# Token rows gathered whole and laid out by transfers within SBUF, token numbers as single bfloat16 values

### What does this kernel compute?

```python
# B, T, D, F, E = 8, 1024, 512, 1024, 16; N = B*T = 8192; C = N // E = 512
xprev = concatenate([cond[:, None, :], x[:, :-1]], axis=1)
xk = x + (xprev - x) * time_maa_k
xr = x + (xprev - x) * time_maa_r
e_idx = token_ids.reshape(N) * 5099 % E
onehot = (e_idx[:, None] == arange(E)[None, :])
pos = take_along_axis(cumsum(onehot, axis=0), e_idx[:, None], axis=1)[:, 0] - 1
slot = where(pos < C, e_idx * C + pos, E * C)          # over capacity: dropped
expert_in = zeros((E * C + 1, D)).at[slot].set(xk.reshape(N, D))[:E * C].reshape(E, C, D)
h = square(relu(einsum('ecd,edf->ecf', expert_in, w_key)))
expert_out = einsum('ecf,efd->ecd', h, w_value)
y = concatenate([expert_out.reshape(E * C, D), zeros((1, D))])[slot].reshape(B, T, D)
r = sigmoid(einsum('btd,ed->bte', xr, w_recept))
out = x + r * y
```

### What was edited?

The four quarters of a token lie behind one another in `pairs`, so a token is one row of 4 KB. Four gathers now fetch an expert's 512 tokens as whole rows into a buffer of their own (`rows_first` for expert 0, `rows_next` for the others). SyncE then moves them, in 16 transfers within SBUF of 32 partitions by 4 KB (four runs of 1 KB each) to the layout that the transposes read. `pair` has one buffer instead of two. The layout for an expert stands in the same queue as the weights, ahead of the sixth of the eight weight chunks of the expert before it. The list of tokens is used as it comes out of `invert`: no `spread`, no `row_pair`. The number of a token (0 to 8191) is put into the top 16 bits of a float, so one bfloat16 value carries it and `invert` has 64 columns in place of 128; the number is read back by a shift and a subtraction. The constants `ident`, `lane` and `select` go.

```diff
-    PE_COUNT, PE_DROP, PE_INVERT, PE_SPREAD = 12, 22, 41, 44
+    EXP_BASE = 63
+    TOKEN_SHIFT = 23 - (J.bit_length() - 1)
+    TOKEN_BASE = EXP_BASE * J
+    PE_COUNT, PE_DROP, PE_INVERT = 12, 22, 40
...
-        pair_odd = sb("pair_odd", [P, SB, 2 * DQ], F32)
+        rows_next = sb("rows_next", [P, ST, 2 * D], F32)
...
-        pair_even = sb("pair_even", [P, SB, 2 * DQ], F32)
+        pair = sb("pair", [P, SB, 2 * DQ], F32)
...
+        token_pairs = pairs.rearrange("(n q) c -> n (q c)", q=Q)
...
+            def lay_out(e):
+                if e > 0:
+                    sp.wait_ge(s_block, 2 * KD * e)
+                for t in range(ST):
+                    sp.wait_ge(s_fetch[t], 16 * (e + 1))
+                for b in range(Q):
+                    for q in range(Q):
+                        sp.dma_start(pair[q * BLOCK:(q + 1) * BLOCK, b:SB:Q, :],
+                                     token_rows(e)[b * BLOCK:(b + 1) * BLOCK, :,
+                                                   q * 2 * DQ:(q + 1) * 2 * DQ]).then_inc(s_pair, 16)
...
+                if g == LAY_OUT_FIRST:
+                    lay_out(0)
                 store_gates(g)
+            lay_out(1)
             for n in range(RAW_SLOTS + KD, E * NCH):
+                if n % NCH == RAW_SLOTS + 2 and n > NCH:
+                    if n // NCH + 1 < E:
+                        lay_out(n // NCH + 1)
                 load_weight(n)
...
-            def gather_pairs(e):
-                if e >= 2:
-                    pool.wait_ge(s_block, 2 * KD * (e - 1))
-                for i in range(SB):
-                    a = e * SB + i
-                    pool.indirect_dma_start(pair[e % 2][:, i, :], None, pairs,
-                                            bass.IndirectOffsetOnAxis(row_pair[:, a:a + 1], 0)).then_inc(
-                                                s_pair[e % 2], 16)
+            def gather_rows(e):
+                if e == 1:
+                    pool.wait_ge(s_mix, G * KD)
+                if e > 0:
+                    pool.wait_ge(s_pair, 16 * SB * e)
+                for t in range(ST):
+                    gather(token_pairs, e, t, row_tok, token_rows(e)[:, t, :], s_fetch[t])
...
                 step(dve.tensor_tensor(oh_a[:, :, :, :], by_group(a_b[:, :], A),
                                        each_group(index_b[:, 0:A, :], JG), ALU.is_equal))
                 yield
-                step(dve.tensor_scalar(oh_aw[:, :, 0, :, :], oh_a[:, :, :, :], lane[:, 0:1], None,
-                                       ALU.mult), False)
-                yield
-                dve.tensor_tensor(oh_aw[:, :, 1, :, :], oh_a[:, :, :, :], by_group(index_j[:, :], A),
+                step(dve.tensor_scalar(token_bits[:, :], token_bits[:, :], TOKEN_SHIFT, None,
+                                       ALU.logical_shift_left))
+                step(dve.tensor_copy(token_b[:, :], token_bits[:, :].bitcast(F32)))
+                dve.tensor_tensor(oh_aw[:, :, :, :], oh_a[:, :, :, :], by_group(token_b[:, :], A),
                                   ALU.mult).then_inc(s_oh, 1)
...
-                dve.wait_ge(s_spread, 1)
-                dve.tensor_scalar(row_pair[:, :].rearrange("p (a b) -> p b a", b=Q),
-                                  tok_ps[:, :].rearrange("p (b a) -> p b a", b=Q), float(Q),
-                                  quarter[:, 0:1], ALU.mult, ALU.add).then_inc(s_rows, 1)
+                dve.tensor_scalar(row_tok[:, :], tok_i[:, :], -TOKEN_BASE, None, ALU.add).then_inc(s_rows, 1)
...
                 if c == 0:
-                    dve.wait_ge(s_pair[e % 2], 16 * SB * (e // 2 + 1))
+                    dve.wait_ge(s_pair, 16 * SB * (e + 1))
...
-                    mm = pe.matmul(inv_ps[:, 0:2 * A], oh_b[:, jg, :, i],
-                                   oh_aw[:, jg, :, :, i].rearrange("p h a -> p (h a)"),
+                    mm = pe.matmul(inv_ps[:, :], oh_b[:, jg, :, i], oh_aw[:, jg, :, i],
                                    start=(j == 0), stop=(j == J - 1))
                 mm.then_inc(s_inv, 1)
-
-            def spread():
-
-                pe.wait_ge(s_tok, 1)
-                for b in range(Q):
-                    mm = pe.matmul(tok_ps[:, b * A:(b + 1) * A],
-                                   select[:, b, :, :].rearrange("p q r -> p (q r)"), tok_f[:, :],
-                                   start=True, stop=True)
-                mm.then_inc(s_spread, 1)
```

More of the change, by code:

```diff
@@ L69, in moe_token_shift @@
     NCH = KD + KF // FPC
-    N_CONST = 8
-    PE_COUNT, PE_DROP, PE_INVERT, PE_SPREAD = 12, 22, 41, 44
-    DVE_ROUTE = (6, 8, 14, 16, 18, 19, 24, 25, 26, 28, 29, 30, 32, 33, 34, 36, 37, 42, 45)
+    N_CONST = 6
+    EXP_BASE = 63
+    TOKEN_SHIFT = 23 - (J.bit_length() - 1)
+    TOKEN_BASE = EXP_BASE * J
+    PE_COUNT, PE_DROP, PE_INVERT = 12, 22, 40
+    DVE_ROUTE = (6, 8, 14, 16, 18, 19, 24, 25, 26, 28, 29, 30, 32, 33, 34, 36, 41)
     HALF = C // 2
@@ L82, in moe_token_shift @@
     FIRST_XK = (60, 61, 62, 63)
+    LAY_OUT_FIRST = 12
     FIRST_KEY = (46, 49, 52, 55)
@@ L93, in sem @@
             return ctx.enter_context(nc.semaphore(name))
-        ident = sb("ident", [P, P], F32)
         maar = sb("maar", [P, KD], F32)
@@ L102, in moe_token_shift @@
         row_tok = sb("row_tok", [P, A], I32)
-        row_pair = sb("row_pair", [P, E * SB], I32)
         raw = sb("raw", [P, RAW_SLOTS, CHUNK], F32)
@@ L147, in moe_token_shift @@
             index_b = rt("index_b", [P, P, JB], BF16)
-            index_j = rt("index_j", [P, J], BF16)
+            token_bits = rt("token_bits", [P, J], I32)
+            token_b = rt("token_b", [P, J], BF16)
             oh_b = rt("oh_b", [P, JG, P, JB], BF16)
             oh_a = rt("oh_a", [P, JG, A, JB], BF16)
-            oh_aw = rt("oh_aw", [P, JG, 2, A, JB], BF16)
+            oh_aw = rt("oh_aw", [P, JG, A, JB], BF16)
             b_b = rt("b_b", [P, J], BF16)
@@ L166, in moe_token_shift @@
             empty_excl = rt("empty_excl", [P, E])
-            lane = rt("lane", [P, 1])
             slot_pos = rt("slot_pos", [P, ST])
[L169 to L174, removed]
+            tok_i = rt("tok_i", [P, A], I32)
             zeros = rt("zeros", [P, P + C], BF16)
@@ L180, in moe_token_shift, with token_rows @@
         xrow = sb("xrow", [P, ST, D], F32)
-        pair_even = sb("pair_even", [P, SB, 2 * DQ], F32)
+        pair = sb("pair", [P, SB, 2 * DQ], F32)
         prev_t = sb("prev_t", [P, 2, C], F32)
         cur_t = sb("cur_t", [P, 2, C], F32)
+        with ExitStack() as first:
+            rows_first = first.enter_context(nc.sbuf_tensor("rows_first", [P, ST, 2 * D], F32))
         xk_hi = sb("xk_hi", [P, KD, C], F32R)
         xk_lo = sb("xk_lo", [P, KD, C], F32R)
-        pair = [pair_even, pair_odd]
+        token_pairs = pairs.rearrange("(n q) c -> n (q c)", q=Q)
+        def token_rows(e):
+            return rows_first if e == 0 else rows_next
         group_gate = [gate, wr_raw]
@@ L194, in moe_token_shift @@
         drop_ps = rt_bank[:, 2 * E:2 * E + 1]
-        inv_ps = rt_bank[:, P:P + 2 * A]
-        tok_ps = rt_bank[:, 2 * P:2 * P + Q * A]
+        inv_ps = rt_bank[:, P:P + A]
         s_ids = sem("s_ids")
@@ L215, in moe_token_shift @@
         s_cur = [sem(f"s_cur{t}") for t in range(ST)]
-        s_pair = [sem(f"s_pair{b}") for b in range(2)]
+        s_fetch = [sem(f"s_fetch{t}") for t in range(ST)]
+        s_pair = sem("s_pair")
         s_gat = [sem(f"s_gat{t}") for t in range(ST)]
@@ L220, in moe_token_shift @@
         s_zero = sem("s_zero")
-        s_ident = sem("s_ident")
         s_table = sem("s_table")
@@ L230, in moe_token_shift @@
         s_inv = sem("s_inv")
-        s_tok = sem("s_tok")
-        s_spread = sem("s_spread")
         s_rows = sem("s_rows")
@@ L329, in _ @@
             small_ints = {"allow_small_or_imprecise_dtypes": True}
[L330 to L333, removed]
             pool.iota(residue[:, :], [[unhash, E]], base=0, channel_multiplier=0).then_inc(s_table, 1)
@@ L341, in _ @@
             pool.memset(segment[:, :, :], 1.0).then_inc(s_zero, 1)
-            pool.wait_ge(s_zero, 2)
+            pool.wait_ge(s_zero, 1)
             pool.memset(segment[:, :, 0:1], 0.0).then_inc(s_table, 1)
@@ L345, in _ @@
             pool.memset(ones[:, :], 1.0).then_inc(s_const, 1)
-            pool.wait_ge(s_zero, 3)
+            pool.wait_ge(s_zero, 2)
             pool.affine_select(out=tri[:, :], in_=tri[:, :], compare_op=ALU.is_gt, fill=0.0,
@@ L352, in _ @@
             pool.memset(wide["ones_j"][:, :], 1.0).then_inc(s_const, 1)
-            pool.iota(lane[:, :], [[0, 1]], base=0, channel_multiplier=1,
-                      **small_ints).then_inc(s_const, 1)
-            pool.iota(lane_i[:, :], [[0, 1]], base=0, channel_multiplier=1).then_inc(s_const, 1)
             pool.iota(slot_pos[:, :], [[P, ST]], base=0, channel_multiplier=1,
                       **small_ints).then_inc(s_const, 1)
-            pool.iota(index_j[:, :], [[1, J]], base=0, channel_multiplier=0,
```

(24 more changed lines are left out.)

### What did one profiled run look like?

How to read it: one execution, slowest core, us unless ns; L and a number is a source line. 1 busy time by engine, 2 the same in 40 slices (tenths; PEclk the granted TensorE clock), 3 DMA queues, 4 the chain that set the end, 5 groups by cost and what they waited for, 6 DMA issues and landing times.

```text
span 889.5 us, 10818 instructions
## 1 busy us (share of the span) xinstructions
PE 881.5 (99%) x3923; PEld 726.4 (82%) x3923; DVE 732.6 (82%) x1018; ACT 417.3 (47%) x645; POOL 520.6 (59%) x470
## 2 busy tenths in 40 slices
PE   8999999999999999999999999999999999999997
PEld 6888888888888888888888888888888888888886
DVE  6876855869898989898989898989898988889862
ACT  6865656645344434444444434343535353535350
POOL 2000006677777776767776767676777676772411
PEclk9999999999999999999999999999999999999999
DMA  7675549765858575858484848485857576764521
GB/s 269 199 263 194 194 147 304 241 224 193 277 171 275 170 268 165 270 157 276 150 291 138 291 143 289 153 276 165 264 170 262 180 248 186 237 203 171 175 86 47
DMA packets 72518, 186.40 MB, mean 210 GB/s; under 512 B 10385, under 2 KB 10641, under 8 KB 72465
## 3 DMA queue, kind: packets, MB, share of 16 engines
q1 hardware_dynamic: 44672, 101.79, 35.8%
q0 software_dynamic: 27648, 83.91, 27.7%
q10 hardware_dynamic: 144, 0.00, 0.0%
HBM read 152.11 MB, written 33.55 MB: 209 GB/s over the span
## 4 chain that ended last, share of the span: by engine, by line
PE 97%; DVE 1%; DMA 1%; issue 1%; ACT 0%; POOL 0%; SPq 0%; POOLq 0%
PE acc L847 32%; PE acc L849 32%; PE acc L848 32%; DMA wr_raw<-w_recept_t 1%; PE rt_bank L919 0%; DVE mix L701 0%; DVE xr_lo L711 0%; ACT xr_hi L448 0%; POOL out L390 0%; PE rt_bank L928 0%; DVE gate L758 0%; DVE xrow L761 0%; DVE wr_lo L766 0%; ACT wr_hi L490 0%; ACT gate L457 0%
## 5 line engine op out<-in xcount | busy, mean ns | idle before, releaser
L383 POOL DMA_INDIRECT pair_even<-pairs,row_pair x128 | 141.1, 1102 | 164.4 <-DVE row_pair L675 125.7
L482 ACT ACTIVATE hid<-acc 128x512 f32<-128x512 f32 x128 | 76.7, 600 | 262.2 <-PE acc L849 262.2
L847 PE MATMUL acc<-xk_hi,wk_hi 128*128 128x512 f32 x512 | 199.5, 390 | 0.0
L849 PE MATMUL acc<-xk_hi,wk_lo 128*128 128x512 f32 x512 | 199.4, 389 | 0.0
L847 PE MATMUL acc<-wv_hi,h_hi 128*128 128x512 f32 x512 | 199.3, 389 | 0.0
L848 PE MATMUL acc<-wv_lo,h_hi 128*128 128x512 f32 x512 | 199.3, 389 | 0.0
L849 PE MATMUL acc<-wv_hi,h_lo 128*128 128x512 f32 x512 | 199.2, 389 | 0.0
L848 PE MATMUL acc<-xk_lo,wk_hi 128*128 128x512 f32 x512 | 199.2, 389 | 0.0
L383 POOL DMA_INDIRECT pair_odd<-pairs,row_pair x128 | 142.1, 1110 | 43.5 <-issue 38.7
L390 POOL DMA_INDIRECT out<-xrow,row_tok x64 | 84.1, 1314 | 110.4 <-DVE xrow L761 100.3
L746 DVE TENSOR_TENSOR hid<-hid 128x512 f32<-128x512 f32 x128 | 88.4, 691 | 50.7 <-ACT hid L482 49.0
(11 more groups left out here) (120 smaller groups left out, 1233.3 us busy)
## 6 DMA issues: line engine op xcount, KB each, us to landing
raw<-w_key SPq DMA_DIRECT2D x64, 512.0 KB, 4.9
raw<-w_value SPq DMA_DIRECT2D x64, 512.0 KB, 4.0
xT<-xs_t SPq DMA_DIRECT2D x13, 1026.0 KB, 7.8
gates<-gate SPq DMA_DIRECT2D x8, 1024.0 KB, 5.2
gates<-wr_raw SPq DMA_DIRECT2D x8, 1024.0 KB, 5.4
xT<-xs_t SPq DMA_DIRECT2D x11, 256.5 KB, 6.1
pair_even<-pairs,row_pair POOLq DMA_INDIRECT x128, 3.3
pair_odd<-pairs,row_pair POOLq DMA_INDIRECT x128, 3.1
```

What stands on the lines that cost most here:

```text
L383: pool.indirect_dma_start(pair[e % 2][:, i, :], None, pairs, bass.IndirectOffsetOnAxis(row_pair[:, a:a + 1], 0)).then_inc(s_pair[e % 2], 16)
L482: act.activation(hid[:, n % H_SLOTS, :], acc[n % 4][:, :], ACT.Relu).then_inc(s_relu, 1)
L847: pe.matmul(bank[:, :], hi, m_hi, start=first, stop=False)
L849: return pe.matmul(bank[:, :], lo, m_hi, start=False, stop=last)
```

### What were the times without the change?

| What | Value |
| --- | --- |
| Time, median of 3 runs | 891.65 us (890.62 to 891.94) |
| The profiled execution: its time, its span | 891.22 us, 889.5 us |
| TensorE busy | 881.5 us, 99% of the span |
| VectorE, ScalarE, GpSimd busy | 732.6 us, 417.3 us, 520.6 us |
| Granted TensorE clock | 0.999 of full speed |
| DMA traffic | 186.40 MB, mean 210 GB/s |
| Queue of SyncE (q1) | 101.79 MB, 35.8% of 16 engines' span |
| One issue of a weight chunk by SyncE (`w_value`) | 0.37 us |
| Queue of the gathers and scatters (q0) | 83.91 MB, 27.7% |
| DMA share, 481.8 to 492.4 us and 492.4 to 503.0 us | 0.67 and 0.88 |

### Faster or slower?

Change in run time: +10.6%.

The kernel takes 986.09 us (median of 8 runs, 981.58 to 989.07) where the kernel before took 891.39 us (median of the 8 runs taken beside these): 1.106 of it, 95% interval 1.104 to 1.108. Nothing near that was forecast.

What follows compares the result with a forecast made beforehand. The prediction took TensorE's back-to-back matmuls as the bound: 0.8 to 1.8 us less if nothing new waits, likeliest about 1 us saved, giving 890.7 us, range 888.8 to 903.

Steps and rivals of the forecast that it cites:

- TensorE sets the end: Whole kernel: the chain of waits is 97% matmuls, so only removed TensorE instructions or new waits for TensorE count.
- The saving: On TensorE: 0.84 us of spread matmuls removed, 0 to 1 us from half the inversion columns; sum 0.8 to 1.8 us.
- The sixteen issues take about 6 us: SyncE's queue, per expert: 0.37 us an issue, issued by 489.5 us, so the next weight chunk goes 2 us late.
- The 2.1 MB move at the queue's own 320 GB/s in 6.6 us: Layout transfers inside SBUF, per expert: done by 496 us, no wait reaches TensorE; weight transfers land in about 4 us.
- The layout itself is in time: Per expert: layout transfers are issued by 489.5 us, and the layout is wanted only near 507 us.
- The way to slower: Layout transfers over 32 partitions at half rate, 13 us; chunk lands about 501 us, 14 experts lose 1 us each: 904 us.
- GpSimd's saved issues don't count: Gathers per expert, sixteen to four: saves GpSimd about 12 us of issue each time, but nothing on the chain waits.

### Why was the prediction wrong?

The forecast was 890.7 us, a saving of about 1 us; the kernel took 986.09 us, 1.106 of the time before (1.104 to 1.108). The main cause is the form of the sixteen layout transfers for each expert: each moves 128 KB from one block of 32 partitions to a block of 32, in runs of 1 KB. With the layout left out the kernel took 888.2 us. Two things of the form each make the next weight chunk late, and each was measured apart, in kernels that move the same 2.1 MB without the rearrangement. The first is the narrow span, 32 partitions at each end, which slows the DMA engines: in four transfers 946.2 us with it, 888.3 us over all 128 partitions; in sixteen transfers with runs of 1 KB 986.1 us (the change itself) and 934.3 us. The second is the number of transfers: over all 128 partitions in runs of 1 KB, 934.3 us in sixteen transfers, 888.3 us in four. In one expert of each, the weight chunk behind them was issued 11.2 us after the layout began with sixteen, and 4.2 us with four.

Point by point:

- TensorE sets the end, and only a new wait can cost much. That held. TensorE's idle time grew by 62.7 us and its busy time by 34.9 us, together the 97.6 us by which the span grew.
- The saving. Of 0.8 to 1.8 us, 0.84 us were the products that spread the token numbers, and the 64 products that invert the list were to bring 0 to 1 us, since their pace was taken for that of the weight loads. With 64 columns in place of 128 they took 1.95 us in place of 3.69 with the same weight loads, so the columns did set the pace. That term was mis-sized (1.74 us), and the kernel with all of the change but the layout is 2.9 us faster than before.
- The sixteen issues take about 6 us, by the 0.37 us of a weight chunk, so that the next chunk goes 2 us late. This step failed. In an expert in the middle of the run they took 13.2 us, 0.83 us each, and 10.0 us with only 2 KB in each transfer, 0.63 us each. Over the run half of the issues took 0.62 us or less and the longest 2.77 us. The next weight chunk went not 2 us late but 9.2: at 491.1 us, where its slot was free at 481.8, when VectorE had split the third `w_key` chunk.
- The 2.1 MB move at the queue's own 320 GB/s in 6.6 us, and the weight chunk behind them lands in about 4 us, so that no wait reaches TensorE. This step failed, and what failed it was the shape and not the bytes. In four transfers of 128 partitions the same bytes passed while all traffic together had 385 to 421 GB/s, and the kernel took 887.4 us (one run). In the shape of the change the engines were as busy (share 1.0), but all traffic together had 249 to 262 GB/s. The weight chunk was there 8.1 us after its issue, where the median landing of such a chunk was 4.0 us before. The Trainium skill, "SBUF — State Buffer", section "Door 1: The DMA port swizzle", says that partitions 0 to 31 reach 8 of the 16 ports on the DMA side, and so half the rate. The trace agrees in kind: 234 to 262 GB/s with the span of 32 against 385 to 421 GB/s with all 128 partitions, other traffic included in both.
- The layout itself is in time. That held: the trace shows no wait of VectorE for it.
- The way to slower: a transfer over 32 partitions may run at half the rate, the chunk lands at about 501 us, and 1 us is lost in each of 14 experts, 904 us. This named one of the two causes, and saw that VectorE has hardly any idle time, but its price was far too small, and the stated range, to 903 us, ended below even that. With the narrow span in four transfers alone, so with few issues, the kernel took 946.2 us, 57.9 us more than with all 128 partitions. The estimate let the chunk land 4 us after the layout was done; with the narrow span in four transfers the median landing of a `w_value` chunk was 11.2 us after its issue, ScalarE waited 75.0 us for such chunks over the run, and TensorE, besides standing idle, was busy 21.9 us longer (900.5 us beside 878.6) at a lower mean clock (0.978 beside 1.000), which the price left out.
- The clock. It was in no term of the sum. In the same expert in the middle of the run ScalarE waited 5.3 us; TensorE then stood for 3.05 us, and its granted clock fell to 0.50 (1.2 GHz) in the stretch after. Over the run the mean clock is 0.964 in place of 0.999, and the 34.9 us of longer busy time are over a third of the loss.
- GpSimd's saved issues don't count. Right: its busy time fell from 520.6 to 294.8 us and nothing came of it.

Another queue was no way out. With GpSimd issuing the layout, the kernel took 973.6 us (one run): in an expert in the middle of it the last weight chunk was cast 9 us after its issue, while the DMA engines were full at 220 to 253 GB/s. The Trainium skill, "DMA: Bandwidth & Descriptors", section "Issuing engines are not separate DMA queues", says that transfers issued by ScalarE, SyncE or GpSimd all run on the same 16 DMA engines and interleave there. This run agrees: another issuer took 12.5 us off the change's time (986.1 less 973.6) and left 82 of the 95 us.

What stays open: most of the narrow transfers (12 of 16 in the change, all of the four) moved rows to other partitions and the wide ones left every row in its own, so the width was not separated from the change of partition. Why sixteen transfers with all their bytes cost 46.1 us where sixteen of 2 KB cost some 12 (900.1 less 888.2) was not tested either. And the two costs don't simply add up (46.1 and 57.9 us over 888.3 would be 992 us, the span of 32 in sixteen 4 KB runs took 967.9, the change 986.1), and whether the 18 us between those last two come from short runs together with the narrow span, or from the other choice of rows, was not separated. Nor was it tried to place the layout elsewhere among the weight chunks.

### What carries over to other kernels?

Price a transfer within SBUF by its form, not by its bytes: how many issues it puts ahead of what is needed next in its queue, and how many partitions each end spans. The same 2.1 MB were free in four transfers over 128 partitions and cost 98 us in sixteen over 32 (986.1 less 888.2). The free ones left every row in its partition, though, and so didn't do the work of the layout; no run here does that rearrangement within SBUF cheaply. When an engine at 99% is fed by a chain of engines without slack, ask of each new transfer which load stands behind it; a wait of a few microseconds comes back with a slow clock on top. A gather that lands rows where they are wanted may be cheaper than fewer gathers and a second move: here sixteen gathers for each expert went with 891.4 us, four and the layout with 986.1.

### What did the runs show of the hardware that was not expected?

- The time of an issue on SyncE did not go by its bytes. A transfer of the layout took 0.63 us with 2 KB and 0.83 us with 128 KB on average, four runs of 1 KB in each of 128 partitions 1.06 us (median, 512 KB), and a weight chunk of 512 KB 0.37 us.
- A DMA share of 1.0 stood beside anything from 220 to 421 GB/s.
- Runs of 1 KB in place of 4 KB cost nothing within SBUF when the transfer had all 128 partitions: 888.3 us beside 887.4 us (one run). The Trainium skill, "DMA: Bandwidth & Descriptors", section "Why small descriptors are slow (HBM only)", says that transfers within SBUF don't pay for small descriptors; these two runs agree.
- Bfloat16 products with 128-column weights followed each other every 58 ns with 128 columns moving and every 30 ns with 64.
